# Two transformer layers with cross-attention: a quarter of the probability transposes through VectorE and DRAM, and cross-attention steps laid out anew

## The chip, the cores and the metric

The kernel runs on all 8 NeuronCores of one Trainium2 chip, each with its own eighth of the batch and with no exchange between cores. The metric is the device time in microseconds of the slowest core. Engines are named as in the profile: PE is TensorE, DVE VectorE, ACT ScalarE, POOL GpSimd, SP the engine that issues DMAs.

## The reference

x has 64 sequences of 128 rows and 128 features; the context has 64 x 77 rows of 96 features. Two layers follow one another, each of three parts with a residual sum:

```
x = attention(norm1(x), norm1(x), Wq1, Wk1, Wv1, Wo1, bo1) + x     # self, 128 keys
x = attention(norm2(x), context,  Wq2, Wk2, Wv2, Wo2, bo2) + x     # cross, 77 keys
h, gate = split(norm3(x) @ Wff1 + bff1);  x = (h * gelu(gate)) @ Wff2 + bff2 + x
attention: 16 heads of 64: softmax(q k^T / 8) v, heads joined (1024), @ Wo + bo
```

All is float32. The norms have gains and shifts.

## The kernel before

A core holds B = 8 sequences ("batches"). For each head the product A = Wk^T Wq is made once (items "p"), then W = A times the keys' rows (items "w"), so that scores are rows times W (`make_scores`). Products that need accuracy are three matmuls of a high and a low part (`three`, L505 to L507). Values are items "v" (two halves of eight heads), items "x" are transposed and normed rows, items "a" the feed-forward products.

The unit of work is four heads of one batch (HG = 4); a batch has UPB = 4 units, a phase (self or cross) 32, a layer two phases and the feed-forward part, and PERIOD = 73 steps lie between two layers' starts. Each engine's program is written as one loop over the same steps S, in order, and semaphores join them. In step S:

- PE (L696 to L730): scores of unit S into one of two PSUM banks, one item (`plan.first`), transposes of the probabilities of unit S-3 (`turn_probs`, L640, four of 128x128 or 128x77 into tr_ps), where S-4 is the last unit of a batch the weighing of the values (`weigh_values`, L657, 16 matmuls), where S-5 is the last the projection with Wo (`project`, L670, 8 matmuls in two halves), then further items (`plan.rest`, `plan.late`).
- DVE (L895 to L960): row maxima of unit S (L902), low parts of items, the reciprocal of the sums of unit S-1 (L926), the copies of both weighed halves from ot_ps to ot (L934), V copies (L830), residual sums (L863), row statistics.
- ACT (L787 to L801): exponentials of unit S-1 (L774), high part of the first item, copy of the transposes from tr_ps into the ring pt (L785), high parts of the other items.
- POOL: multiplies the probabilities of unit S-1 by the reciprocals (L492), norm statistics, splits of weights into high and low parts.
- SP (L380 to L427): issues all loads in a fixed order, each behind the wait for what frees its buffer, and the stores of the result.

A step number within a layer modulo 4 tells the kind of step: weighing falls on 3, projection on 0. `Plan` (L84 to L162) holds in which step each item is made: `CROSS_W_AT` (L46) for W of cross-attention, the counts in L115 for W of self-attention, L137 for V. In cross-attention W products of the second group are made during batches 0 to 3; batches 4 to 7 have none.

## Time and profile before

| | us |
|---|---|
| median of 3 runs (452.33 to 452.59) | 452.55 |
| the profiled execution | 452.26 |
| its span, slowest core (the eight: 449.2 to 450.5) | 450.5 |
| PE busy | 438.4 |
| ACT busy | 332.3 |
| DVE busy | 320.3 |
| POOL busy | 171.4 |

The span runs from the first to the last instruction in the profile, 1.8 us less than the execution's own time. Busy time of PE counts a matmul to the end of its pipeline, so neighbours overlap; in the chain of waits each piece counts only as far as it moves the chain on. All cores ran at the full granted TensorE clock.

### The profile page before, as it was taken

To read this page: it belongs to the slowest core of one execution; us is meant where nothing else is said; L and a number is where in the kernel's file an instruction comes from. 1 tells how busy PE (TensorE), PEld (TensorE's weight loads), DVE (VectorE), ACT (ScalarE), POOL (GpSimd) and SP (SyncE) were. 2 spreads that over 40 slices of the span, in tenths; PEclk is the share of its full clock that TensorE was granted. 3 is DMA by queue.
4 is the path that set the end of the run, shared out by engine and by line. 5 is a ranking of instruction groups with operands and counts; after the bars stand their busy time and mean duration, and the time that the engine had idled before them with its cause. 6 is when DMAs were issued, how large, how long until landed. Compare 5 with 4: busy or idle time off the path is not lost.

```text
span 450.5 us, 10660 instructions; the slowest of 8 cores (449.2 to 450.5 us)
## 1 busy us (share of the span) xinstructions
PE 438.4 (97%) x3702; PEld 392.4 (87%) x3702; DVE 320.3 (71%) x780; ACT 332.3 (74%) x1343; POOL 171.4 (38%) x220
## 2 busy tenths in 40 slices
PE   8999999999999999999999999999999999999997
PEld 8878898888998997888988889898899899888897
DVE  3979687687767666765779776768876776676564
ACT  2787888778888877875368978787888788676722
POOL 2445643432324553431222545333423334434320
PEclk9999999999999999999999999999999999999999
DMA  7910000003001002000022000000100000000001
GB/s 202 265 37 0 2 2 1 0 3 95 1 10 39 2 2 95 1 1 2 1 83 82 1 2 1 1 1 2 49 1 2 1 2 2 0 2 1 1 1 48
DMA packets 4661, 11.81 MB, mean 26 GB/s; under 512 B 1344, under 2 KB 1856, under 8 KB 4608
## 3 DMA queue, kind: packets, MB, share of 16 engines
q1 hardware_dynamic: 4608, 11.13, 8.2%
q8 instruction: 30, 0.49, 0.4%
q14 instruction: 23, 0.19, 0.1%
HBM read 10.61 MB, written 0.52 MB: 25 GB/s over the span
## 4 chain that ended last, share of the span: by engine, by line
PE 86%; DVE 5%; ACT 5%; issue 2%; POOL 1%; ACTq 0%; POOLq 0%; DVEq 0%
PE ot_ps L657 13%; PE ot_ps L670 12%; PE tr_ps L640 11%; PE it_ps L505 9%; PE it_ps L507 8%; PE it_ps L506 8%; PE sc_ps L505 7%; PE sc_ps L506 5%; PE sc_ps L507 5%; ACT probs L774 3%; PE tr_ps L685 2%; PE ot_ps L685 2%; PE it_ps L525 1%; PE it_ps L563 1%; DVE xn L891 1%
## 5 line engine op out<-in xcount | busy, mean ns | idle before, releaser
L492 POOL TENSOR_TENSOR probs<-probs,rrec 128x308 f32<-128x308 f32 (+1 forms) x128 | 111.7, 873 | 213.2 <-DVE rrec L926 213.0
L774 ACT ACTIVATE probs<-sc_ps,nmax 128x128 f32<-128x128 f32 (+1 forms) x512 | 171.4, 357 | 6.4 <-DVE nmax L902 6.1
L774 ACT ACTIVATION_READ_ACCUMULATOR probs<-sc_ps,nmax 128x1 f32 x512 | 110.3, 215 | 0.0
L785 ACT COPY pt<-tr_ps 77x512 f32<-77x512 f32 (+1 forms) x128 | 75.7, 591 | 40.8 <-PE tr_ps L640 40.4
L821 DVE TENSOR_TENSOR w_lo<-it_ps,w_hi 128x312 fp32r<-128x312 f32 (+1 forms) x128 | 73.5, 584 | 28.8 <-ACT w_hi L748 27.4
L748 ACT CAST w_hi<-it_ps 128x312 fp32r<-128x312 f32 (+1 forms) x128 | 64.2, 506 | 30.8 <-PE it_ps L507 27.8
L902 DVE TENSOR_REDUCE nmax<-sc_ps 128x4 f32<-128x308 f32 (+1 forms) x128 | 73.5, 575 | 7.3 <-PE sc_ps L507 6.0
L640 PE MATMUL tr_ps<-ident,probs 128*128 128x128 f32 (+1 forms) x512 | 77.3, 273 | 0.2
L640 PEld LDWEIGHTS tr_ps<-ident,probs 128*128 128x128 f32 (+1 forms) x512 | 62.8, 143 | 8.5 <-issue 1.0
L657 PE MATMUL ot_ps<-pt,v_sb 128*64 128x128 f32 (+1 forms) x1024 | 63.0, 276 | 0.0
L670 PE MATMUL ot_ps<-wo_sb,ot 128*128 128x128 f32 x512 | 62.4, 275 | 0.0
L657 PEld LDWEIGHTS ot_ps<-pt,v_sb 128*64 128x64 f32 (+1 forms) x1024 | 55.2, 137 | 5.7 <-issue 5.7
L670 PEld LDWEIGHTS ot_ps<-wo_sb,ot 128*128 128x128 f32 x512 | 59.7, 192 | 0.0
L505 PE MATMUL sc_ps<-w_hi,xt_hi 128*128 128x312 f32 (+1 forms) x128 | 52.2, 408 | 4.6 <-ACT probs L774 3.8
L934 DVE COPY ot<-ot_ps 128x512 f32<-128x512 f32 x64 | 42.9, 685 | 11.1 <-PE ot_ps L657 10.6
L830 DVE COPY v_sb<-it_ps 128x512 f32<-128x512 f32 (+1 forms) x64 | 43.4, 681 | 3.0 <-PE it_ps L507 1.6
L506 PE MATMUL sc_ps<-w_lo,xt_hi 128*128 128x312 f32 (+1 forms) x128 | 45.0, 352 | 0.0
L507 PE MATMUL sc_ps<-w_hi,xt_lo 128*128 128x312 f32 (+1 forms) x128 | 44.9, 351 | 0.0
L505 PE MATMUL it_ps<-xt_hi,a_hi 128*128 128x256 f32 x128 | 38.5, 301 | 2.0 <-DVE xt_lo L854 0.9
L507 PE MATMUL it_ps<-xt_hi,a_lo 128*128 128x256 f32 x128 | 36.1, 282 | 0.0
L506 PE MATMUL it_ps<-xt_lo,a_hi 128*128 128x256 f32 x128 | 36.0, 281 | 0.0
L505 PEld LDWEIGHTS sc_ps<-w_hi,xt_hi 128*128 128x128 f32 x128 | 24.1, 189 | 13.4 <-ACT probs L774 6.1
(96 smaller groups left out, 699.3 us busy)
## 6 DMA issues: line engine op xcount, KB each, us to landing
raw<-in_wqk SPq DMA_DIRECT2D x4, 512.0 KB, 5.4
wo_sb<-in_wo SPq DMA_DIRECT2D x4, 512.0 KB, 7.4
raw<-in_wqk SPq DMA_DIRECT2D x4, 448.0 KB, 7.8
hid<-in_wv SPq DMA_DIRECT2D x2, 512.0 KB, 6.7
raw<-in_w SPq DMA_DIRECT2D x2, 512.0 KB, 4.0
hid<-in_wv SPq DMA_DIRECT2D x2, 384.0 KB, 6.8
f_sb<-in_w SPq DMA_DIRECT2D x1, 512.0 KB, 12.3
bo_bc<-in_bo SPq DMA_DIRECT2D x1, 384.0 KB, 10.2
```

The lines of the kernel that those rows point to most:

```text
L492: nc.gpsimd.tensor_tensor(pr, pr, rrec[:, k % PRING, :].unsqueeze(2).to_broadcast([P, HG, J]), ALU.mult).then_inc(probs_normed, 1)
L505: nc.tensor.matmul(out_, l_hi, r_hi, start=True, stop=False)
L506: nc.tensor.matmul(out_, l_hi, r_lo, start=False, stop=False)
L507: return nc.tensor.matmul(out_, l_lo, r_hi, start=False, stop=True)
L640: ins = nc.tensor.transpose(tr_ps[0:J, t * P:(t + 1) * P], probs[:, k % PRING, t, 0:J], ident[:])
L657: ins = nc.tensor.matmul(ot_ps[half][DH * (h % 2):DH * (h % 2) + DH, col:col + P], v_sb[0:J, ab % VRING, h * DH:(h + 1) * DH], pt[0:J, u % ...
L670: ins = nc.tensor.matmul(y_ps[:, 0:P], ot[:, half, ch, :], wo_sb[:, n, c, :], start=(c == 0), stop=(c == CHUNKS - 1))
L748: nc.scalar.copy(w_hi[:, w_slot(g), cols], src[:, 0:ph.HI * ph.GJ]).then_inc(item_hi_s, 1)
L774: ins = nc.scalar.activation(probs[:, k % PRING, t, 0:ph.J], sc_ps[k % 2][:, t * ph.JP:t * ph.JP + ph.J], ACT.Exp, bias=nmax[:, k % PRING, ...
L785: nc.scalar.copy(pt[0:J, k % TRING, :], tr_ps[0:J, :]).then_inc(pt_s, 1)
L821: nc.vector.tensor_tensor(w_lo[:, w_slot(g), cols], src[:, 0:ph.HI * ph.GJ], w_hi[:, w_slot(g), cols].bitcast(F32), ALU.subtract).then_inc ...
L902: nc.vector.tensor_reduce(nmax[:, k % PRING, :], sc_ps[k % 2][:, 0:HG * ph.JP].rearrange("p (h j) -> p h j", h=HG)[:, :, 0:ph.J], AX.X, AL ...
```

## The change

1. Of the four units of a batch the first (BY_SQUARES = 1) is no longer transposed by PE and copied by ACT. DVE transposes its 32x32 squares within SBUF (`turn_squares`, in step S-3 of the unit, into sq). SP stores the squares in a DRAM scratch `turns` (256 KB in self-, 192 KB in cross-attention), waits until they are there, and loads them back, each row of squares to its key partitions of `pt_sq`, in four or three DMAs of rows of 512 bytes (`move_squares`). The weighing waits for these (`moved`) and reads its first four heads from pt_sq, [keys, 4 squares, 32 queries].
2. SP's loads are issued from within the same loop over steps as these moves, in step order.
3. The ring pt has three units in place of five.
4. The weighed half 0 is copied by ACT, half 1 by DVE (`copy_weighed`); each has its own semaphore.
5. In cross-attention, except for the last batch, the projection's half 1 is made one step after half 0, and the residual sum with it (`in_two_steps`).
6. In cross-attention both V halves are made in the same step, the third after the weighing; W products of the second group and one of self-attention's are spread differently over the steps.

```diff
+BY_SQUARES = 1
+BY_PE = UPB - BY_SQUARES
...
-VRING, PRING, TRING = 2, 4, 5
+VRING, PRING = 2, 4
+SQUARE, SQUARES = 32, 4
...
-              2 * [2] + 2 * [5] + 2 * [6] + 3 * [9] + 3 * [10] + 2 * [13] + 2 * [14])
+              [2, 3, 4, 4, 5, 5, 6, 7, 8, 8, 9, 9, 10, 11, 12, 13])
...
-                for s, count in enumerate((0, 0, 3, 1, 0, 2, 2, 0)):
+                for s, count in enumerate((0, 0, 3, 1, 0, 1, 2, 1)):
...
-                        late = half if n or b % 2 else 0
+                        late = 1 if n else half if b % 2 else 0
...
+def in_two_steps(n, b):
+    return n == 1 and b < B - 1
...
-        pt = sb("pt", [P, TRING, HG * P])
+        pt = sb("pt", [P, BY_PE, HG * P])
+        sq = sb("sq", [P, SQUARES, BY_SQUARES * HG, SQUARE])
+        pt_sq = sb("pt_sq", [P, SQUARES, BY_SQUARES * HG, SQUARE])
...
+        def turned_by_pe(k):
+            return k // UPB * BY_PE + max(0, k % UPB + 1 - BY_SQUARES)
+        def wait_probs_free(engine, k):
+            if k % UPB < BY_SQUARES:
+                engine.wait_ge(squares_turned, k // UPB * BY_SQUARES + k % UPB + 1)
+            else:
+                engine.wait_ge(turned, turned_by_pe(k))
+        def moved_by(ab):
+            return 16 * sum(PHASES[bb // B % 2].squares for bb in range(ab + 1))
...
+        def copy_weighed(engine, copy, ab, half):
+            engine.wait_ge(pv, 2 * ab + HALF_NO[half] + 1)
+            if ab:
+                engine.wait_ge(y_half, 2 * (ab - 1) + half + 1)
+            copy(ot[:, half, :, :], ot_ps[half][:].rearrange("p (c n) -> p c n", n=P)).then_inc(ot_s[half], 1)
+        HALF_NO = (0, 1)
...
-            for L in range(LAYERS):
-                sp.wait_ge(item_made, done("p", L, 0, 1, 1))
-                load_raw(L, 1, 0)
-                load_raw(L, 1, 1)
-                splits_done(("wv", L, 0, 1))
-                if L:
-                    sp.wait_ge(ff_y, L * B)
-                load_wv(L, 1)
-                if L:
-                    sp.wait_ge(y_half, 2 * att_batch(L, 0, 0))
-                    load_wo(L, 1)
-                sp.wait_ge(item_made, done("p", L, 1, 1, 1))
-                sp.dma_start(raw_f, w1[L]).then_inc(f1_in, 16)
-                if L + 1 < LAYERS:
-                    splits_done(("wv", L, 1, 1))
-                    load_wv(L + 1, 0)
-                    sp.wait_ge(y_half, 2 * att_batch(L, 1, 0))
-                    load_wo(L + 1, 0)
-                    splits_done(("f1", L, 0, 1))
-                    load_raw(L + 1, 0, 0)
-                    load_raw(L + 1, 0, 1)
+            def move_squares(L, n, b):
+                ab = att_batch(L, n, b)
+                sp.wait_ge(squares_turned, (ab + 1) * BY_SQUARES)
+                squares = PHASES[n].squares
+                if ab:
+                    sp.wait_ge(moved, moved_by(ab - 1))
+                sp.dma_start(turns[:, 0:squares], sq[:, 0:squares].rearrange("p j h c -> p j (h c)")).then_inc(stored, 16)
+                sp.wait_ge(stored, 16 * (ab + 1))
+                if ab:
+                    sp.wait_ge(pv, 2 * ab)
+                for j in range(squares):
+                    rows = min(SQUARE, (PHASES[n].J - j * SQUARE + 15) // 16 * 16)
+                    sp.dma_start(pt_sq[j * SQUARE:j * SQUARE + rows].rearrange("c i h x -> c i (h x)"),
+                                 turns[:, j].rearrange("(i c) x -> c i x", i=SQUARES)[0:rows]).then_inc(moved, 16)
+            for S in STEPS:
+                L, T = divmod(S, PERIOD)
+                if L < LAYERS and S >= 0:
+                    if T == 0:
+                        sp.wait_ge(item_made, done("p", L, 0, 1, 1))
+                        load_raw(L, 1, 0)
+                        load_raw(L, 1, 1)
+                    if T == 2:
+                        splits_done(("wv", L, 0, 1))
+                        if L:
+                            sp.wait_ge(ff_y, L * B)
+                        load_wv(L, 1)
+                    if T == 3 and L:
+                        sp.wait_ge(y_half, 2 * att_batch(L, 0, 0))
+                        load_wo(L, 1)
+                    if T == 28:
+                        sp.wait_ge(item_made, done("p", L, 1, 1, 1))
+                        sp.dma_start(raw_f, w1[L]).then_inc(f1_in, 16)
+                    if T == 28 and L + 1 < LAYERS:
+                        splits_done(("wv", L, 1, 1))
+                        load_wv(L + 1, 0)
+                    if T == UNITS + 12 and L + 1 < LAYERS:
+                        sp.wait_ge(y_half, 2 * att_batch(L, 1, 0))
+                        load_wo(L + 1, 0)
+                    if T == UNITS + 19 and L + 1 < LAYERS:
+                        splits_done(("f1", L, 0, 1))
+                        load_raw(L + 1, 0, 0)
+                        load_raw(L + 1, 0, 1)
+                unit = unit_at(S - T_LAG)
+                if unit and unit[3] == BY_SQUARES - 1:
+                    move_squares(*unit[:3])
...
-                if k:
-                    pe.wait_ge(pt_s, k)
+                if turned_by_pe(k) > 1:
+                    pe.wait_ge(pt_s, turned_by_pe(k) - 1)
...
-                pe.wait_ge(pt_s, k + 1)
-                pe.wait_ge(ot_s, 2 * ab)
+                pe.wait_ge(pt_s, turned_by_pe(k))
+                for half in range(2):
+                    pe.wait_ge(ot_s[half], ab)
...
                 for half in range(2):
+                    if half == 0:
+                        pe.wait_ge(moved, moved_by(ab))
                     for h in range(half * HEADS // 2, (half + 1) * HEADS // 2):
-                        u, t, col = k - UPB + 1 + h // HG, h % HG, h % (HEADS // 2) // 2 * P
+                        u, t, col = h // HG, h % HG, h % (HEADS // 2) // 2 * P
+                        turned_h = pt_sq[0:J, :, h, :] if u < BY_SQUARES else pt[0:J, u - BY_SQUARES, t * P:(t + 1) * P]
                         ins = nc.tensor.matmul(ot_ps[half][DH * (h % 2):DH * (h % 2) + DH, col:col + P],
-                                               v_sb[0:J, ab % VRING, h * DH:(h + 1) * DH],
-                                               pt[0:J, u % TRING, t * P:(t + 1) * P], start=True, stop=True)
+                                               v_sb[0:J, ab % VRING, h * DH:(h + 1) * DH], turned_h, start=True, stop=True)
                     ins.then_inc(pv, 1)
...
+            def project(L, n, b, q, k, halves=range(2)):
...
-                for half in range(2):
-                    pe.wait_ge(ot_s, 2 * ab + half + 1)
+                for half in halves:
+                    pe.wait_ge(ot_s[half], ab + 1)
...
-                if unit:
+                if unit and unit[3] >= BY_SQUARES:
                     turn_probs(*unit)
...
-                    project(*unit)
+                    project(*unit, range(1 if in_two_steps(*unit[1:3]) else 2))
+                halved = unit_at(S - Y_LAG - 1)
+                if halved and halved[3] == UPB - 1 and in_two_steps(*halved[1:3]):
+                    project(*halved, (1,))
...
-                    act.wait_ge(turned, k - PRING + 1)
+                    wait_probs_free(act, k - PRING)
...
-                act.wait_ge(turned, k + 1)
-                if k >= TRING:
-                    act.wait_ge(pv, (k - TRING) // 2 + 1)
-                nc.scalar.copy(pt[0:J, k % TRING, :], tr_ps[0:J, :]).then_inc(pt_s, 1)
+                act.wait_ge(turned, turned_by_pe(k))
+                if k >= UPB:
+                    act.wait_ge(pv, 2 * att_batch(L, n, b))
+                nc.scalar.copy(pt[0:J, q - BY_SQUARES, :], tr_ps[0:J, :]).then_inc(pt_s, 1)
...
-                if unit:
+                if unit and unit[3] >= BY_SQUARES:
                     copy_turned(*unit)
-                for it in plan.late.get(S - 1, []) + plan.rest.get(S, []):
+                unit = unit_at(S - PV_LAG)
+                late = plan.late.get(S - 1, []) + plan.rest.get(S, [])
+                if unit and unit[3] == UPB - 1:
+                    copy_weighed(act, nc.scalar.copy, att_batch(*unit[:3]), 0)
+                for it in late:
                     item_hi(it)
...
+            def turn_squares(L, n, b, q, k):
+                ab, squares = att_batch(L, n, b), PHASES[n].squares
+                dve.wait_ge(probs_normed, k + 1)
+                if q == 0 and ab:
+                    dve.wait_ge(stored, 16 * ab)
+                nc.vector.transpose(sq[:, 0:squares, HG * q:HG * (q + 1), :].rearrange("p j t c -> p t j c"),
+                                    probs[:, k % PRING, :, 0:squares * SQUARE].rearrange("p t (j c) -> p t j c", c=SQUARE)
+                                    ).then_inc(squares_turned, 1)
...
+                unit = unit_at(S - T_LAG)
+                if unit and unit[3] < BY_SQUARES:
+                    turn_squares(*unit)
                 unit = unit_at(S - PV_LAG)
                 if unit and unit[3] == UPB - 1:
-                    ab = att_batch(*unit[:3])
-                    for half in range(2):
-                        dve.wait_ge(pv, 2 * ab + half + 1)
-                        if ab:
-                            dve.wait_ge(y_half, 2 * (ab - 1) + half + 1)
-                        nc.vector.tensor_copy(ot[:, half, :, :], ot_ps[half][:].rearrange("p (c n) -> p c n", n=P)).then_inc(ot_s, 1)
+                    copy_weighed(dve, nc.vector.tensor_copy, att_batch(*unit[:3]), 1)
                 unit = unit_at(S - Y_LAG)
-                last_rows = unit and unit[3] == UPB - 1
+                last_rows = unit and unit[3] == UPB - 1 and not in_two_steps(*unit[1:3])
+                if not last_rows:
+                    unit = unit_at(S - Y_LAG - 1)
+                    last_rows = unit and unit[3] == UPB - 1 and in_two_steps(*unit[1:3])
```

## Rows read from the trace of the kernel before

**Rows 1.** The page's busy time by engine: busy us, share of span, instructions

```profile
PE 438.4 (97%) x3702; PEld 392.4 (87%) x3702; DVE 320.3 (71%) x780; ACT 332.3 (74%) x1343; POOL 171.4 (38%) x220
```

**Rows 2.** The page's granted TensorE clock in 40 slices, 9 is full

```profile
PEclk9999999999999999999999999999999999999999
```

**Rows 3.** The page's chain that ended last, shares by engine

```profile
PE 86%; DVE 5%; ACT 5%; issue 2%; POOL 1%; ACTq 0%; POOLq 0%; DVEq 0%
```

**Rows 4.** Waits of TensorE: total us, times, longest us

```profile
PE sc_ps L505 <- ACT probs L774: 3.8, 10, 0.7
```

**Rows 5.** Groups by form: busy us, mean ns, then idle before and its releaser

```profile
L934 DVE COPY ot<-ot_ps 128x512 f32<-128x512 f32 x64 | 42.9, 685 | 11.1 <-PE ot_ps L657 10.6
L640 PE MATMUL tr_ps<-ident,probs 128*128 128x128 f32 x256 | 38.6, 273 | 0.2
...
L785 ACT COPY pt<-tr_ps 128x512 f32<-128x512 f32 x64 | 38.2, 596 | 13.2 <-PE tr_ps L640 12.9
...
L854 DVE TENSOR_TENSOR xt_lo<-xn,xt_hi 128x512 fp32r<-128x512 f32 x6 | 4.2, 692 | 4.5 <-ACT xt_hi L753 4.5
```

**Rows 6.** Stretches: length, busy PE, PEld, DVE, ACT, POOL, clock, DMA share, GB/s

```profile
10.00:50.60 40.60, 38.99 (x296) 33.82 (x296) 34.50 (x70) 32.04 (x119) 20.97 (x26) 1.00 0.33 91
63.23:76.50 13.27, 13.15 (x111) 11.58 (x112) 10.47 (x27) 10.09 (x42) 5.74 (x7) 1.00 0.01 2
128.98:140.49 11.51, 11.16 (x100) 10.06 (x102) 8.70 (x28) 8.76 (x42) 4.00 (x6) 1.00 0.15 48
...
171.80:181.22 9.42, 9.09 (x85) 7.93 (x86) 5.82 (x19) 7.00 (x38) 3.88 (x6) 1.00 0.15 57
...
211.44:240.30 28.86, 27.96 (x256) 26.34 (x255) 23.19 (x61) 14.44 (x36) 4.77 (x9) 1.00 0.14 46
```

**Rows 7.** Chain that ended last in order of time, one cross batch: start, us, what

```profile
171.36 0.44 PE tr_ps L640 x4
171.80 1.90 PE ot_ps L657 x32
...
174.77 1.79 PE ot_ps L670 x16
...
177.00 0.23 PE it_ps L505
...
178.65 1.11 ACT probs L774 x7
...
180.03 0.41 PE sc_ps L505
```

**Rows 8.** Timeline of a cross-attention step: start, us, engine, line, operation

```profile
170.68 0.39 PE L505 MATMUL sc_ps<-w_hi,xt_hi 128*128 128x312 f32 x1 [0.42 <-DVE v_sb L830]
...
170.89 0.34 ACT L774 ACTIVATE probs<-sc_ps,nmax 128x77 f32<-128x77 f32 x1
...
171.40 0.48 DVE L902 TENSOR_REDUCE nmax<-sc_ps 128x4 f32<-128x308 f32 x1 [0.65 <-PE sc_ps L507]
...
172.10 0.61 ACT L785 COPY pt<-tr_ps 77x512 f32<-77x512 f32 x1
172.27 0.18 DVE L926 RECIPROCAL rrec<-rsum 128x4 f32<-128x4 f32 x1 [0.39 <-ACT probs L774]
```

**Rows 9.** The page's DMA issues: KB each, median us to landing

```profile
raw<-in_w SPq DMA_DIRECT2D x2, 512.0 KB, 4.0
...
x<-in_x SPq DMA_DIRECT2D x2, 128.0 KB, 5.0
...
out_y<-x SPq DMA_DIRECT2D x1, 256.0 KB, 2.0
```

**Rows 10.** SP's queue in order of time: start, us, line, what

```profile
104.23 0.35 SPq L409 DMA_DIRECT2D raw<-in_w  x1
...
168.24 0.80 SPq L366 DMA_DIRECT2D raw<-in_wqk  x2
```

More of the change, by code:

```diff
@@ L60, in __init__ @@
         self.w_items = HEADS // heads_per_item
+        self.squares = -(-keys // SQUARE)
 SELF = Attention(0, 2, P, P, 2)
@@ L213, in residual_no, with block_kernel @@
     return (L * 3 + n) * B + b
-def block_kernel(nc, x_in, ctx_in, wqk, wv, wo, bo, par, w1, w2, out):
+def block_kernel(nc, x_in, ctx_in, wqk, wv, wo, bo, par, w1, w2, turns, out):
     plan = Plan()
@@ L319, in block_kernel @@
         scores, nmax_s, exps, recips, probs_normed = sem("scores"), sem("nmax_s"), sem("exps"), sem("recips"), sem("probs_normed")
-        turned, pt_s = sem("turned"), sem("pt_s")
-        pv, ot_s, y_half = sem("pv"), sem("ot_s"), sem("y_half")
+        turned, pt_s, squares_turned, stored, moved = sem("turned"), sem("pt_s"), sem("squares_turned"), sem("stored"), sem("moved")
+        pv, y_half = sem("pv"), sem("y_half")
+        ot_s = [sem(f"ot_s{i}") for i in range(2)]
         gate, gelu, ff_y = sem("gate"), sem("gelu"), sem("ff_y")
@@ L633, in turn_probs @@
                 pe.wait_ge(probs_normed, k + 1)
-                if L and n == 0 and b == 0 and q == 0:
+                if L and n == 0 and b == 0 and q == BY_SQUARES:
                     pe.wait_ge(resid, residual_no(L - 1, 2, B - 1) + 1)
-                if k:
-                    pe.wait_ge(pt_s, k)
+                if turned_by_pe(k) > 1:
+                    pe.wait_ge(pt_s, turned_by_pe(k) - 1)
                 for t in range(HG):
@@ L678, in ff_project @@
                     if b < FG:
-                        pe.wait_ge(*((pt_s, (L + 1) * LAYER_UNITS) if b == 0 else (ot_s, (L + 1) * LAYER_UNITS // 2)))
+                        pe.wait_ge(*((pt_s, turned_by_pe((L + 1) * LAYER_UNITS - 1)) if b == 0 else (ot_s[1], (L + 1) * 2 * B)))
                     else:
```

4 lines of the change are left out of this document (2 added, 2 removed).

## The prediction

> **What bounds the kernel now.** I read the engines' busy times first: TensorE 97% of the span, ScalarE 74%, VectorE 71% [rows 1], at the full granted clock [rows 2]. So matmul time that goes is time that goes, unless another engine's chain is close behind. The chain that ended last says how close: 86% PE, 5% each for VectorE and ScalarE, 2% issue [rows 3]. The waits of TensorE name one repeated stall: scores (L505) waited for the exponentials (L774) ten times, 3.8 us together [rows 4]. By stretches, from one weighing of values to the next: a self-attention batch takes about 13.3 us with 0.1 us of PE idle, a cross-attention batch that also makes W products about 11.5, one without W products 9.42, of which 0.33 is idle [rows 6]. Two stretches are not TensorE's: the start (10 to 50.6 us, 1.6 idle) and, slightly, the layer's end [rows 6].
>
> In cross-attention without W the chain in order of time shows the place of the stall: four transposes 0.44 us, weighing 1.90, projection 1.79, one V half 0.23 x 3; then the chain leaves TensorE for the exponentials (1.11 us, from 178.65) and returns at 180.03 [rows 7]. ScalarE's program is in order: the exponentials of a unit stand behind the copy of the transposes of the step before, so from the end of a step's transposes to the scores two steps on at least a copy (0.59 [rows 5]) and four exponentials (about 1.3) must pass, 1.9 us, and there TensorE has too little work between: one scores, one V half, one set of transposes, 0.44 + 0.69 + 0.44 = 1.6.
>
> **Step 1, transposes that leave TensorE.** Of four units of a batch the first is no longer transposed there: 2 layers x 2 phases x 8 batches = 32 units x 0.44 us [rows 7] = 14.1 us. The busy time of the group (38.6 us [rows 5], and as much again for the 77-column shape) would give a quarter of 77 = 19 us, but it counts overlapping tails; the chain's pieces are the price on the path. Where another engine sets the end, it is not gained: the first batch of each layer and half of the next, three batches in all, half of 0.44 lost each, 0.7. Left: 13.4 us.
>
> **Step 2, the stall in cross-attention.** The projection's second half (0.9 us) moves one step on, both V halves stand in the same step after it. I followed one batch by the durations above: step lengths on TensorE become weigh 0.52 + 1.90, project 0.52 + 0.44 + 0.90, project 1.86 again, V 0.52 + 0.44 + 1.40 = 2.36, in sum 8.5 us (0.52 is a scores with its start-up). ScalarE needs four times 1.21 for exponentials (170.89 to the copy at 172.10 [rows 8]), three copies of 0.59 and one of 0.60, 7.2 us. Counted from the weighing step's scores: the weighed half is ready at 1.67 and copied by 2.27; the exponentials of that step's scores, whose maxima are there at 1.2 (171.88 less 170.68 [rows 8]), follow by 3.5, and the bank is wanted at 4.28, 0.8 later. The next exponentials stand behind a copy that ends at 4.12 and end at 5.35, wanted at 6.14. The last copy ends 0.5 us ahead of the weighing. The ring of turned units shrinks from five to three, so the first copy of a batch waits for the weighing of the batch before, over at 2.42, a whole microsecond before that copy's input is there. So the stall goes: 9.42 - 9.09 idle = 0.33 [rows 6], and the first scores after it costs 0.41 instead of 0.15 [rows 7]; of these 0.6 I take 0.45. There are eight such windows (four in each layer, 162.36 to 200.46 and 381.42 to 419.52): 3.6 us. What is late next there is ScalarE, at 7.2 of 8.5.
>
> **Step 3, work put on other engines.** ScalarE loses 32 copies of 0.596 and gets 32 copies of the weighed half, same 128x512 from PSUM: nothing. It now waits for the weighing's first half before the next exponentials, which start 0.95 us later than they could and still have the 0.8 us named. At the layer's end the cast of the ff rows stands behind that copy; the projection it could delay has 0.5 us over. VectorE loses 32 of its 64 copies of 685 ns and gets 32 block transposes. No row shows one; the nearest is a 128x512 SBUF to SBUF operation, 692 ns [rows 5], so 0.69 for self and 0.55 for the 384 columns of cross (between that and 0.48 for 308 [rows 8]): nothing in sum. Bounds 0.48 and twice 0.69; it is on a path only through step 4.
>
> The Trainium skill, in "VectorE: DVE Perf Modes", section "Rules for kernel authors", speaks against this: a 128x128 transpose belongs on TensorE where PSUM will do as destination, and the section "The three transpose paths" gives 311 ns for the vector engine's blocks of one 128x128 bf16 against 390. Four of them would be, as an estimate by that page, 1.24 us where I take 0.55. No run here shows it; the trace puts TensorE's at 0.11 us a piece on the path.
>
> **Step 4, the new round trip.** Squares leave VectorE, SP issues a store of 192 or 256 KB to DRAM, waits, issues three or four loads of 64 KB, and TensorE's weighing waits for them four steps after. Behind that wait stands everything of TensorE. Price of the trip: a 256 KB store landed in 2.0 us from issue, the quickest 512 KB load in 4.0, a 128 KB load in 5.0 in the crowded start [rows 9]. An issue takes SP 0.4 us [rows 10]. For a 64 KB load alone I take 2.2 (nearer the store of like size than the crowded start). Trip in cross: 0.1 + 2.0 + 0.1 + 2 x 0.4 + 2.2 = 5.2, in self 5.6; upper bound with 5.0 for each transfer 11.3 us. Time there is: the reciprocal ahead of the block transpose ends at 172.45, 1.8 us after scores began at 170.68 [rows 8]; plus 0.55 is 2.3; the weighing is one batch and 0.5 us after those scores: 8.5 + 0.5 - 2.3 = 6.7 us in cross without W, 9.2 with W, 11.0 in self. So it is hidden, by 1.5 us where it is tightest.
>
> Lower bound of its cost nothing. SP's own queue: its loads now stand between these moves. w1 and wv (104.23 before) move behind the squares of a self batch, at most 6 us later, and are wanted 18 steps on; wo and wv of layer 1 are issued ahead of its first squares. One collides: the next layer's two wqk halves, 1 MB, issued at 168.24 [rows 10], end about 5.4 us later, just as the squares of cross batch 4 are stored at 173. I charge 0.5 us. Strided reads of 32-column pieces, more semaphore waits and W products in new steps: 0.5, bounds 0 and 2.
>
> **The sum.** 13.4 + 3.6 - 0.5 - 0.5 = 16.0 us. The profiled execution took 452.26 us (span 450.5 and 1.8 around it), 0.3 under the median of 452.55; 452.55 - 16.0 = 436.5 us.
>
> **Rivals.** (a) *The round trip is late in the short batches and the kernel slower.* Mechanism: a batch cannot be shorter than trip + 1.8 us. With a trip of 9.3 us the ten short cross batches take 11.1 instead of 8.5, 26 us, and the time is 436.5 + 26 = 463. It costs 10 us for each us of trip over 6.7; the gain is gone at 8.3. For it: 5.0 us for 128 KB [rows 9], and two accesses to memory one after the other while eight cores do the same. Against: 2.0 us for stores that eight cores also made together. Chance 0.12. The Trainium skill ("DMA: Bandwidth & Descriptors", section "Latency and other measured facts") puts an HBM access at 0.2 us on average and 2 us at high load; no row here shows an access by itself. (b) *Trip of 7.0 to 8.2 us*: at 7.5, 8 us lost, 444.5. Chance 0.15. (c) *ScalarE and VectorE take over in self-attention*, where they are busy 10.1 to 10.5 of 13.3 us: TensorE's 0.44 is only half gained in 24 batches, 5 us, and 441.5. Chance 0.13. (d) *The moving operand from pt_sq, 32-column pieces, takes twice its 0.119 us* (1.90 / 16): 128 matmuls, 15 us, so 451.5, no change. The scores read W in pieces already, of whole 77 or 128 columns, without loss. Chance 0.04.
>
> **How the numbers follow.** Forecast 0.56, own range 432.5 to 440. (a) 0.12, (b) 0.15, (c) 0.13, (d) 0.04. The low end adds the charges back (1.0) and the rest of the 12 us of PE idle in part: 431.5. High end 451: above it lies most of (a) alone. A measurement of this kernel tells 0.2%, 0.9 us, from no change: faster 0.84, within 0.04, slower 0.12.
>
> **What would show it.** In the trace after: transposes x384 at 0.11 us on the chain; cross batches without W at 8.5 us from weighing to weighing and the wait of scores for exponentials gone (step 2), self batches at 12.8 (step 1); block transpose of 0.55 to 0.7 us (step 3); loads of pt_sq landing over 1 us ahead of the weighing (step 4). I am wrong if weighing waits for DMA in batch after batch, or if self batches keep 13.3 us with ScalarE or VectorE on the chain.

## The result

The changed kernel took 435.52 us (median of 4 runs, 434.61 to 437.20), the one before 452.57 in the same jobs: ratio 0.963, 95% interval 0.960 to 0.966. Forecast were 436.5 us, range 431.5 to 451. The profiled execution took 434.61 us, its span is 432.8 against 450.5. Medians and ranges here and below are of executions in the chip's faster state; left out are one of the run with the old projection (492.10 us, the clock of one die at 0.82 to 0.88) and two of the run with two units by squares (494.29 and 495.85 us).

The page of the changed kernel: busy time by engine, granted clock, and the chain that ended last, as in [rows 1 to 3]:

```profile
PE 420.8 (97%) x3574; PEld 377.8 (87%) x3574; DVE 313.7 (72%) x780; ACT 333.0 (77%) x1343; POOL 171.1 (40%) x220
...
PEclk9999999999999999999999999999999999999999
...
PE 86%; DVE 5%; DMA 3%; ACT 3%; issue 1%; SPq 1%; POOL 1%; DVEq 0%
```

TensorE has 128 instructions less. ScalarE has as many as before, and its busy time is nearly the same (333.0 against 332.3 us); its part of the chain fell from 5 to 3%. New on the chain is DMA with 3%: of it 2% is the load of x at the start, the rest a single round trip of squares.

Stretches of the changed kernel, columns as in [rows 6]: a self-attention batch, the stretch from the last self batch to the first cross batch, and a cross batch without W products:

```profile
61.91:74.74 12.83, 12.68 (x106) 11.18 (x108) 10.26 (x27) 10.02 (x38) 5.76 (x7) 1.00 0.14 42
125.19:137.98 12.79, 11.82 (x102) 10.40 (x104) 9.71 (x30) 9.44 (x44) 3.99 (x6) 1.00 0.09 31
166.43:174.78 8.35, 8.35 (x81) 7.51 (x82) 5.58 (x19) 7.21 (x39) 3.61 (x7) 1.00 0.41 155
```

Against [rows 6]: 13.27 became 12.83, 11.51 became 12.79 with 0.97 us of PE idle, 9.42 with 0.33 idle became 8.35 with none. Of TensorE's waits of scores for exponentials [rows 4] four are left:

```profile
PE sc_ps L560 <- ACT probs L835: 2.3, 4, 0.7
```

All four lie at the start of the two layers (26.9, 28.8, 237.6 and 239.5 us), where the kernel before has four as well; the six in cross batches without W are gone. Taking the start of every weighing in both profiles, the distances give this account from the start to the last of the 32 weighings:

| stretches | us saved | of it 0.44 a batch |
|---|---|---|
| start to the first weighing | 0.46 | 2 x 0.44, half of it lost |
| 14 in self-attention | 6.6 | 14 x 0.44, and 0.12 more in each of four (cause not traced) |
| between the layers | 0.88 | 2 x 0.44 |
| 6 in cross-attention with W (three a layer) | 0.9 | 6 x 0.44 = 2.6, so 1.7 lost |
| 8 in cross-attention without W | 8.7 | 8 x 0.44 = 3.5, so 5.1 more |
| last of each layer | 0 | the last batch's squares lie in the stretch before |

In sum 17.5 us, of the 17.7 by which the spans differ.

### The profile page after: what moved, and what is told of

Same layout as the page of the kernel before. It is cut to its first block, busy times and chain, and to the rows that moved or that the text cites. A ratio compares the mean times of both kernels' runs of the same rounds, so it can differ in the third digit from the quotient of the medians.

```text
span 432.8 us, 10613 instructions; the slowest of 8 cores (431.4 to 432.8 us)
## 1 busy us (share of the span) xinstructions
PE 420.8 (97%) x3574; PEld 377.8 (87%) x3574; DVE 313.7 (72%) x780; ACT 333.0 (77%) x1343; POOL 171.1 (40%) x220
## 4 chain that ended last, share of the span: by engine, by line
PE 86%; DVE 5%; DMA 3%; ACT 3%; issue 1%; SPq 1%; POOL 1%; DVEq 0%
PE ot_ps L716 14%; PE ot_ps L728 13%; PE it_ps L560 9%; PE tr_ps L695 9%; PE it_ps L562 8%; PE it_ps L561 8%; PE sc_ps L560 7%; PE sc_ps L561 6%; PE sc_ps L562 6%; PE tr_ps L743 2%; DMA x<-in_x 2%; PE ot_ps L743 2%; PE it_ps L618 1%; ACT probs L835 1%; PE it_ps L580 1%
## 5 line engine op out<-in xcount | busy, mean ns | idle before, releaser
L846 ACT COPY pt<-tr_ps 128x512 f32<-128x512 f32 (+1 forms) x96 | 56.9, 593 | 18.3 <-PE tr_ps L695 17.3
L728 PE MATMUL ot_ps<-wo_sb,ot 128*128 128x128 f32 x512 | 64.7, 275 | 0.0
L728 PEld LDWEIGHTS ot_ps<-wo_sb,ot 128*128 128x128 f32 x512 | 60.8, 192 | 0.0
L695 PE MATMUL tr_ps<-ident,probs 128*128 128x128 f32 (+1 forms) x384 | 57.7, 272 | 0.0
L695 PEld LDWEIGHTS tr_ps<-ident,probs 128*128 128x128 f32 (+1 forms) x384 | 47.7, 143 | 4.9
L716 PE MATMUL ot_ps<-pt,v_sb 128*64 128x128 f32 (+1 forms) x768 | 47.4, 273 | 0.0
L716 PEld LDWEIGHTS ot_ps<-pt,v_sb 128*64 128x64 f32 (+1 forms) x768 | 43.1, 137 | 0.0
L394 ACT COPY ot<-ot_ps 128x512 f32<-128x512 f32 x32 | 18.7, 585 | 14.7 <-PE ot_ps L716 14.7
```

What stands on the lines that cost most here:

```text
L695: ins = nc.tensor.transpose(tr_ps[0:J, t * P:(t + 1) * P], probs[:, k % PRING, t, 0:J], ident[:])
L716: ins = nc.tensor.matmul(ot_ps[half][DH * (h % 2):DH * (h % 2) + DH, col:col + P], v_sb[0:J, ab % VRING, h * DH:(h + 1) * DH], turned_h, s ...
L728: ins = nc.tensor.matmul(y_ps[:, 0:P], ot[:, half, ch, :], wo_sb[:, n, c, :], start=(c == 0), stop=(c == CHUNKS - 1))
L846: nc.scalar.copy(pt[0:J, q - BY_SQUARES, :], tr_ps[0:J, :]).then_inc(pt_s, 1)
```

## Where the two surprises are

Two kinds of stretch moved otherwise than forecast: the cross batches without W gained more, and the stretch from the last self batch to the first cross batch lost. The chain that ended last in order of time (start, us, what) for a cross batch without W of the changed kernel, beside [rows 7]:

```profile
166.43 1.90 PE ot_ps L716 x32
...
169.40 0.89 PE ot_ps L728 x8
...
171.17 0.89 PE ot_ps L728 x8
...
172.50 0.24 PE it_ps L560
...
173.21 0.44 PE tr_ps L695 x4
173.65 0.24 PE it_ps L560
...
174.34 0.15 PE sc_ps L560
```

It never leaves TensorE. The scores at 174.34 cost 0.15 where those behind the stall cost 0.41 [rows 7]: not only the idle 0.33 is gone, the start-up after it too.

The same view of the stretch that grew, in the same kernel:

```profile
128.59 1.79 PE ot_ps L728 x16
130.38 0.14 PE it_ps L560
...
130.84 0.43 ACT w_hi L809
...
131.30 0.04 DVE w_lo L886
131.33 0.36 issue
131.70 0.29 DVE x L928
...
133.08 1.03 POOL rstd L505
...
135.29 0.33 DVE xn L966
135.62 0.39 DVE nmax L977
136.01 0.40 DVE w_lo L886
136.41 0.04 issue
136.45 0.66 PE it_ps L618 x4
```

Behind the projection (128.59) TensorE now makes a W product that was not in this step before (130.38, the second 4 in CROSS_W_AT). VectorE's program has that product's low part ahead of the residual sum L928, and so the sum starts at 131.70, 1.3 us after the projection was over. From the sum on everything is a chain to the rows of the next group: statistics, the power on GpSimd, xn, and TensorE waits 1.0 us for the transposes of L618. In addition this stretch has two W products more than before (0.87 us), which later stretches have less; that part cancels. What is lost is the rest: 11.51 - 0.44 + 0.87 would be 11.94, and it takes 12.79, so 0.85 us in each layer.

## The experiments

The jobs' runs of the kernel before had medians of 452.4 to 452.6 us.

**The squares alone.** The new layout undone, squares and ScalarE's copy left:

```diff
-              [2, 3, 4, 4, 5, 5, 6, 7, 8, 8, 9, 9, 10, 11, 12, 13])
+              2 * [2] + 2 * [5] + 2 * [6] + 3 * [9] + 3 * [10] + 2 * [13] + 2 * [14])
...
-                for s, count in enumerate((0, 0, 3, 1, 0, 1, 2, 1)):
+                for s, count in enumerate((0, 0, 3, 1, 0, 2, 2, 0)):
...
-                        late = 1 if n else half if b % 2 else 0
+                        late = half if n or b % 2 else 0
...
-    return n == 1 and b < B - 1
+    return False
```

> The squares through DRAM and the halves' copies stay, the layout is the old one: projection in one step, V halves, W of self- and of cross-attention where they were. Theory (the two parts add up): a cross batch without W keeps the stall and takes 9.42 - 0.44 = 9.0 us instead of 8.35, the stretch from the last self batch to the first cross batch falls back by 0.86 us per layer beside its W products; 435.5 + 8 x 0.64 - 1.7 = 438.9 us. Rival (the stall went because the transposes and the copy behind them went, not by the layout): short batches at 8.4 us, 433.8 us.

Measured 439.27 us (438.69 to 439.58), ratio 0.970 (0.967 to 0.973). Short cross batches took 8.93 to 9.00 us (one a layer 9.33, see below), and TensorE's waits (total us, times, longest) show the ten of [rows 4] again:

```profile
PE sc_ps L560 <- ACT probs L835: 4.3, 10, 0.7
...
PE it_ps L618 <- DVE w_lo L886: 0.8, 2, 0.4
```

The theory held within 0.4 us: the squares are worth 13.2 us by themselves, the stall went with the layout, and the wait of L618 is 0.4 in each layer without it, 1.0 with it. One stretch in each layer, from the first to the second cross batch, gained nothing by the squares alone (11.40 against 11.37 us): there the projection waits 0.2 us for VectorE's copy of the weighed half, and with the layout the stretch has its 0.44.

**The layout alone.** Four units by TensorE, ring of five:

```diff
-BY_SQUARES = 1
+BY_SQUARES = 0
...
-        pt = sb("pt", [P, BY_PE, HG * P])
+        pt = sb("pt", [P, 5, HG * P])
...
-                if k >= UPB:
-                    act.wait_ge(pv, 2 * att_batch(L, n, b))
+                if k >= 5:
+                    act.wait_ge(pv, (k - 5) // 2 + 1)
...
```

> All four units of a batch are transposed on TensorE and copied by ScalarE into a ring of five, no squares, no DRAM; the new layout of cross-attention and ScalarE's copy of the weighed half 0 stay. Theory: every batch is 0.44 us longer than in the changed kernel, short cross batches 8.8 us, 435.5 + 14.1 = 449.6 us. Rival (ScalarE, with one copy more than in either kernel, 7.8 of 8.8 us, is late for the scores): short cross batches at 9.4 us, 454 us, the layout worth nothing without the squares.

Measured 448.76 us (448.52 to 449.38), ratio 0.991 (0.988 to 0.994). The 28 distances between weighings that hold one batch's first transposes are 0.41 to 0.57 us longer than in the changed kernel, the one between the layers, which holds two, 0.87, the last of each layer 0.03; short batches take 8.77. So 3.7 us from the layout and 13.2 from the squares (both against the 452.50 us of the kernel before in that job) make 16.9 of the 17.05 measured: the parts add up, and ScalarE is not late even with one copy more.

**Which part of the layout removes the stall.** First the projection back in one step:

```diff
-    return n == 1 and b < B - 1
+    return False
```

> Changed kernel with the projection of cross-attention in one step, V halves and W products as in the changed kernel. Theory (the stall stood between the transposes of step 1 and the scores of step 3 modulo 4, and both V halves in between plus 0.9 us of projection fill it; V alone adds 0.7 us to a gap of 1.6 against 1.9 to 2.1 needed): the scores do not wait, short batches stay at 8.35 to 8.45 us, 435.5 to 436.5 us. Rival (the second half of the projection is what fills it): short batches 8.9 us, 440 us.

Measured 435.70 us (435.20 to 436.23), ratio 0.963 (0.962 to 0.965). Short batches stay at 8.33 to 8.35, one at 8.51; one stretch with W products in each layer is 0.33 longer. Then, with the projection in two steps, the V halves back apart:

```diff
-                        late = 1 if n else half if b % 2 else 0
+                        late = half if n or b % 2 else 0
```

> Changed kernel with the V halves of cross-attention in two steps as before, the projection in two steps. Theory (with 0.9 us of projection behind the transposes of step 1 the gap is 0.9 + 0.44 + 0.70 + 0.44 = 2.5 us against 2.1 needed): no stall either, 435.5 to 436.5 us, so that either edit alone would do. Rival (V in one step is what fills it): short batches 8.9 us and waits of scores for exponentials, 440 us.

Measured 437.37 us (436.82 to 437.46), ratio 0.967 (0.965 to 0.968). Short batches take 8.62 to 8.73 (one a layer 9.05, the one that holds the row transposes of the feed-forward part and takes 8.73 in the changed kernel), and one of them 9.56 behind a wait for pt_sq. TensorE's waits:

```profile
PE sc_ps L560 <- ACT probs L835: 2.3, 4, 0.7
PE ot_ps L716 <- ACT pt L846: 2.2, 9, 0.3
```

The scores no longer wait in these batches, as expected (the four waits left are those of the changed kernel, at the starts of the layers). Instead the weighing waits up to 0.3 us for ScalarE's last copy. Each of the two edits alone takes the stall of the scores away; only both V halves together also give the copy its time. Undoing V costs 0.3 in each short batch, undoing the projection nothing there, undoing both 0.6 (squares alone, above). But V apart also shortens the stretch that grew by 0.61 us in each layer (12.80 to 12.19; L618 waits 0.5 in place of 1.0), and costs 0.32 two stretches later. So V in one step loses something where the phases meet and gains more behind it; V apart in the first cross batch alone was not tried.

**W products one by one.** All of cross-attention's second group back in pairs:

```diff
-              [2, 3, 4, 4, 5, 5, 6, 7, 8, 8, 9, 9, 10, 11, 12, 13])
+              2 * [2] + 2 * [5] + 2 * [6] + 3 * [9] + 3 * [10] + 2 * [13] + 2 * [14])
```

> Changed kernel with the W products of cross-attention's second group where they were before (pairs in steps 2, 5, 6, three in 9 and 10, pairs in 13 and 14). Theory: the W product made behind the projection in step 4 holds back VectorE's residual sum, and with it norms and row transposes of step 6; without it the wait of L618 falls from 1.0 to 0.3 us or less in each layer, 435.5 - 1.5 = 434.0 us. Rival (W one by one saves stalls elsewhere, worth as much): 435.5 us or more, with new waits in steps 9 to 14.

Measured 437.70 us (436.81 to 438.32), ratio 0.966 (0.963 to 0.969): the rival in its time. In the second layer the four stretches from the last self batch's own on differ by +0.42, -1.45, +0.74 and +1.24, in sum +0.95. The wait of L618 is gone, but six waits of V halves for low parts of W, 2.5 us, came in its place, and in the slowest core's first layer a wait of 0.9 for pt_sq. The first two of a layer's three stand ahead of the steps 9 to 14 that the rival named. Only the one product moved:

```diff
-              [2, 3, 4, 4, 5, 5, 6, 7, 8, 8, 9, 9, 10, 11, 12, 13])
+              [2, 2, 3, 4, 5, 5, 6, 7, 8, 8, 9, 9, 10, 11, 12, 13])
```

> Changed kernel, one W product moved from step 4 to step 2, so that none is made behind the projection in step 4; the others stay one by one. Theory: the wait of L618 falls from 1.0 us to 0.3 or less per layer, 434.0 us, no new wait. Rival (the wait comes from the bank that the V halves and a W product of step 6 take before the transposes, whatever step 4 does): L618 still waits 1.0 us, 435.5 us.

Measured 436.20 us (434.45 to 438.69), ratio 0.963 (0.959 to 0.968), which says nothing on 1 us. In the trace the mechanism shows: in each layer the stretch ahead is 0.87 us longer and the one that had grown 1.27 shorter, so 0.4 gained, half of what I expected. TensorE's waits:

```profile
PE it_ps L618 <- DVE w_lo L886: 0.8, 2, 0.4
PE it_ps L560 <- DVE w_lo L886: 0.4, 2, 0.2
```

The moved product itself is 0.43 us (three matmuls of 0.14 on the chain). Without it the second stretch is 0.84 shorter: all of the 0.85 that it had lost, so the residual sum behind that product's low part is the cause. And the first is 0.44 longer by a new stall, which the theory had excluded: a V half waits for the low part of the product in its new step (0.2 us idle at 124.17, and its first matmul then costs 0.46 where the next cost 0.23).

The slowest core (core 1) lost the gain, and more, elsewhere: its batch 4 came 1.86 us and batch 5 another 1.59 us late. Chain of that core, then stretches of it (columns as in [rows 6]):

```profile
167.39 4.53 DMA turns<-sq
...
172.79 3.17 DMA pt_sq<-turns
176.09 2.42 PE ot_ps L716 x32
...
180.34 0.76 PE tr_ps L695 x4
```

```profile
166.00:172.00 6.00, 6.00 (x66) 5.83 (x67) 3.47 (x11) 5.54 (x29) 2.10 (x3) 1.00 0.52 165
172.00:176.00 4.00, 2.29 (x14) 1.56 (x12) 3.76 (x16) 2.35 (x13) 1.88 (x3) 1.00 0.18 41
176.00:182.00 6.00, 5.91 (x53) 5.60 (x54) 2.49 (x5) 2.70 (x11) 0.70 (x1) 0.72 0.21 63
182.00:188.00 6.00, 6.00 (x61) 5.36 (x62) 4.79 (x13) 5.44 (x28) 3.80 (x5) 1.00 0.02 2
```

The store of the squares took 4.5 us until its end was seen (2.0 is usual), with the 1 MB of the next layer's wqk halves issued 3.9 us ahead of it. TensorE stood idle for 1.7 of 4 us, and then the granted clock was 0.72 over 6 us, part of them at the lower of its two levels (1.2 GHz): transposes of 0.76 where 0.44 is usual. The stall of 1.8 us cost 3.4. In the same kernel core 7 waited 1.3 us at that place, the other six cores not at all.

**The trip made longer.** The store is issued again, each time after the one before has landed:

```diff
+                for again in range(1):
+                    sp.wait_ge(stored, 16 * (2 * ab + again + 1))
+                    sp.dma_start(turns[:, 0:squares], sq[:, 0:squares].rearrange("p j h c -> p j (h c)")).then_inc(stored, 16)
-                sp.wait_ge(stored, 16 * (ab + 1))
+                sp.wait_ge(stored, 16 * 2 * (ab + 1))
...
-                    dve.wait_ge(stored, 16 * ab)
+                    dve.wait_ge(stored, 16 * 2 * ab)
```

> Changed kernel, the squares are stored to DRAM twice, one store after the other, before they are loaded back: 2.0 us more of round trip. Theory (a batch cannot be shorter than the trip and 1.8 us): the trip is 4.9 us in short cross batches and 5.4 in self, becomes 6.9 and 7.4; short batches go from 8.35 to 8.7 us at most, all others stay: 435.5 to 438.5 us. Rival (the trip is already on the path, or the traffic costs by itself): 2 us in each of some 10 batches or more, 450 us and above.

Measured 447.53 us (444.87 to 448.76), ratio 0.987 (0.983 to 0.991). With two more stores (range(2), counts by 3):

> Changed kernel, the squares are stored three times in a row before they are loaded: 4.0 us more of round trip, 8.8 in cross-attention. Theory: short cross batches at 8.8 + 1.8 = 10.6 us instead of 8.35, ten of them, 22 us more; cross batches with W at the edge, self-attention unchanged at 12.8: 458 us. Rival (no such bound, queue or engines hide it): under 445 us.

Measured 480.49 us (479.16 to 484.32), ratio 1.064 (1.058 to 1.069). TensorE's wait for pt_sq and the page's granted clock over 40 slices, first with one store more:

```profile
PE ot_ps L719 <- DMA pt_sq<-turns: 9.5, 9, 2.6
```

```profile
PEclk9999999999999999899999999999999999979999
```

Then the same two views with two stores more:

```profile
PE ot_ps L719 <- DMA pt_sq<-turns: 29.3, 15, 3.5
```

```profile
PEclk9998999999999979989999999999999989797999
```

The bound is there, and with one store more most self-attention batches keep their lengths within 0.02 us, so the doubled traffic alone costs nothing; but the stretch to the last self batch of the first layer, 10.5 us long, waited on four cores, and with two stores more that stretch waited in both layers on all cores. But my price was too low by far: 2 us more cost 12 where at most 3 were expected, 4 us cost 45 where 22 were. With one store more the cores' spans lie between 435.1 and 447.0 us: two cores lose only 3 us, the slowest waited nine times, up to 2.6 us. So the trips scatter by microseconds from batch to batch and core to core, and what a core loses is the waits and, after some of them, the clock (mean granted clock of the slowest core 0.988, and with two stores more 0.957 to 0.978 on all).

**Two units by squares:**

```diff
-BY_SQUARES = 1
+BY_SQUARES = 2
```

> Changed kernel with the first two units of each batch by squares instead of one: one move of twice the size, a step later, three steps ahead of the weighing. Theory: TensorE saves another 14.1 us, but the trip of a move of twice the size, some 7 us, has one step less: 9.3 + 0.5 - 2.3 = 7.5 us in self-attention (fits), about 4.5 in short cross batches (8.35 x 3/4 + 0.5 - 2.3), so these grow to 10.5 us: 435.5 - 7 (self) + 20 = 448 us. Rival (the trip of twice the size is hardly longer and VectorE takes it): 425 us.

Measured 489.48 us (483.81 to 490.27), ratio 1.076 (1.067 to 1.085). A move of twice the size has one step less; a 512 KB store landed after 2.6 us and the 128 KB loads after 2.9. TensorE's waits:

```profile
PE ot_ps L716 <- DMA pt_sq<-turns: 42.5, 23, 4.1
```

Twenty-three of 32 weighings wait, self-attention's among them, which I expected to fit. The direction was right and the size not. The mean clock of the slowest core was 0.944 (the eight: 0.937 to 0.957), so again waits and clock come together. Of the two forms tried, only the one with one unit fits the step lengths.

**Both halves copied by VectorE**, as before the change:

```diff
-                    copy_weighed(act, nc.scalar.copy, att_batch(*unit[:3]), 0)
+                    pass
...
-                    copy_weighed(dve, nc.vector.tensor_copy, att_batch(*unit[:3]), 1)
+                    for half in range(2):
+                        copy_weighed(dve, nc.vector.tensor_copy, att_batch(*unit[:3]), half)
```

> Changed kernel with both weighed halves copied by VectorE as before, none by ScalarE. Theory (the copy was moved to even out the engines; ScalarE has 0.8 us to spare on the path and VectorE more): nothing to 1 us either way, 435.5 us. Rival (VectorE with block transpose and both copies is late with the second half, or holds back the row maxima): short cross batches 0.5 us longer, 440 us.

Measured 437.35 us (436.70 to 437.61), ratio 0.967 (0.965 to 0.968). In the second layer three stretches are 0.15 to 0.31 longer, 0.6 in sum, and the others not; the median over the cores shows the same in both layers. The slowest core adds a wait of 1.7 us for pt_sq in the first layer, and a lower clock after it. Of the short batches only the third of a layer is longer (9.05 in place of 8.73), the other three are not. So the copy on ScalarE is worth some 1.2 us; the rest of the difference is a wait that other kernels here get too, and whether this edit makes it likelier is open.

**The wqk halves apart.** One behind the loads of batch 4's squares, one behind those of batch 5:

```diff
-                    if T == UNITS + 19 and L + 1 < LAYERS:
+                    if T == UNITS + 20 and L + 1 < LAYERS:
                         splits_done(("f1", L, 0, 1))
                         load_raw(L + 1, 0, 0)
+                    if T == UNITS + 24 and L + 1 < LAYERS:
                         load_raw(L + 1, 0, 1)
```

> Changed kernel; the next layer's two wqk halves (1 MB) are no longer issued together ahead of the squares of cross batch 4 but one behind the loads of its squares and the other behind those of batch 5. Theory: the wait of the weighing of batch 4 for pt_sq, up to 1.8 us on single cores and with it a stretch at the lower clock, goes on every core; the slowest core then stands with the others, 434.3 us, and the runs lie closer together than 434.6 to 437.2. Rival (the late moves come from memory traffic of the other cores, not from this core's own load ahead in the queue): some core still waits 0.5 us or more for pt_sq in cross batches 3 to 5, 435.5 us.

Measured 435.05 us (434.49 to 435.10), ratio 0.961 (0.960 to 0.963). In the profile six of eight cores never wait for pt_sq, two wait once, 0.4 and 0.6 us; but the changed kernel's own profile looks alike (0.5 and 0.7 on two cores), and all four waits are at the first weighing. The long waits at batch 4 showed in variants only. The median is 0.5 under the changed kernel's, which the two intervals don't separate; the runs lie within 0.6 us where the changed kernel's spread over 2.6.

The stores themselves say more than the waits. In the first layer the store of batch 4's squares took 2.6 to 3.7 us until its end was seen on the eight cores of the changed kernel, and 1.9 us on all eight with the halves apart. The loads paid for part of that: those of batch 5's squares, with the second half issued right behind them, took up to 3.4 us (2.7 in the changed kernel) and landed as little as 0.3 us ahead of the weighing.

And the large load is not the only thing that holds such a store up. In the second layer nothing large is issued near batch 4, yet its store took 2.6 to 3.5 us on the eight cores of the changed kernel and no less (2.6 to 3.5) with the halves apart. SP's queue on the slowest core of the changed kernel, the store and the loads that wait for it (start, us, line, what):

```profile
378.00 0.34 SPq L435 DMA_DIRECT2D turns<-sq  x1
381.38 1.25 SPq L441 DMA_DIRECT2D pt_sq<-turns  x3
```

Among the DMA packets of the trace one of 16 KB, of the kind `instruction` (by its name a load of program code, not of data), starts 0.6 us after the issue and takes 1.4 us. The store's last packet ends 2.9 us after the issue, where that of the batch before ended after 1.5. Such an instruction packet lies there on all eight cores. The 81 cross-attention stores of the changed kernel with neither such a packet nor a large load in their time took 1.85 to 1.90 us. In the first layer both lie in the time of batch 4's store in the changed kernel, and neither does with the halves apart, so this run by itself does not divide the delay between them. The large load alone has an effect too: in the run with all W products in pairs seven cores had no instruction packet there, and their stores took 2.3 to 3.8 us. The longest of all (5.3 us, core 7 with one W product moved) had both. No run moved the instruction packets on purpose, so that they are a cause is inferred from the coincidence.

**The best of these together**, with the loads of w2 and the second Wo moved behind the first batch's squares:

```diff
-            sp.dma_start(f2_sb[:], w2).then_inc(f2_in, 16)
-            load_wo(0, 1)
...
+                    if T == 4 and L == 0:
+                        sp.dma_start(f2_sb[:], w2).then_inc(f2_in, 16)
+                        load_wo(0, 1)
...
```

> raw_split and w_early together, and the loads of w2 and of the second Wo, 1 MB wanted only much later, moved from the start to behind the squares of the first batch. Theory: 0.4 us per layer from the W product, 0.5 us from the first weighing's wait, 1.2 us from the wqk halves: 433.4 us. Rival (the wait for pt_sq is only moved to another place by each of these): 435.5 us.

Measured 434.73 us (434.31 to 435.75), ratio 0.961 (0.960 to 0.962): the lowest median of all, but 1.3 us above the expectation and not separated from the changed kernel's by the intervals. The W product gave its 0.4 us per layer again (+0.87 and -1.28), and no batch after the first waited on the slowest core (one did on core 3, 0.5 us in batch 5). The moved loads lost part of it: on that core the first weighing began at 38.72 instead of 36.79. Chain of the start, first of this kernel, then of the changed one:

```profile
29.07 2.31 DMA turns<-sq
...
32.71 5.87 DMA pt_sq<-turns
...
```

```profile
28.77 2.31 DMA turns<-sq
...
32.42 4.23 DMA pt_sq<-turns
36.79 1.97 PE ot_ps L716 x32
```

Large loads issued right behind the small ones seem to delay these as well: over the eight cores the last of the small loads landed 3.8 to 5.9 us after its issue, where in the changed kernel it was 3.4 to 4.5. The other seven cores' first weighings lie between 35.8 and 37.0. Loads issued some steps later were not tried.

## Why the prediction came out as it did

The time was 1.0 us below the forecast. The main mechanism was the forecast one, but two terms were off by more than that and nearly cancel, so part of the closeness is luck. By its steps:

- **Step 1** (13.4 us) was right in size: 0.41 to 0.47 us in 26 of the 28 distances that the run with the layout alone compares, 0.57 in two, and 13.2 us for the squares alone. In the table of stretches its part is 14.1. The start lost 0.4, where I had set aside 0.7 for three batches. On the slowest core a wait of 0.5 for the squares stands there; six cores have no such wait, and as starts differ by 1.5 us from core to core, the cause of the 0.4 is open.
- **Step 2** (3.6 us) was mis-sized: 5.1 us, short batches at 8.35 and not 8.5. I had counted 0.45 of the 0.6 that the idle and the start-up behind it made up, and it was 0.64 in each of the eight. The account of steps that I wrote held (releases in time, no stall), but it gave the projection's second half a part that the V halves alone play in these batches. The step lengths added up to 8.5 because each step had 0.52 for its scores; only the one behind the weighing costs 0.64, the other three 0.44.
- **Step 3** (nothing) was right: block transposes took 681 ns for 128x512 and 554 for 128x384 (0.69 and 0.55 foreseen), and ScalarE's busy time went from 332.3 to 333.0. The groups of the changed kernel:

```profile
L955 DVE STREAM_TRANSPOSE sq<-probs 128x512 f32<-128x512 f32 x16 | 10.9, 681 | 0.0
L955 DVE STREAM_TRANSPOSE sq<-probs 128x384 f32<-128x384 f32 x16 | 8.9, 554 | 0.0
```

The estimate from the Trainium skill ("VectorE: DVE Perf Modes", section "The three transpose paths"), 1.24 us for four transposes of 128x128, is not what the trace shows: one instruction over all four took 0.55 to 0.68.

- **Step 4** had the usual trip right and its scatter wrong. DMA issues of the changed kernel (columns as in [rows 9]), and, from the view of the tile, the landings of the loads of pt_sq:

```profile
pt_sq<-turns SPq DMA_DIRECT2D x96, 64.0 KB, 2.0
turns<-sq SPq DMA_DIRECT2D x16, 256.0 KB, 2.0
turns<-sq SPq DMA_DIRECT2D x16, 192.0 KB, 1.9
```

```profile
DMA to landing us min/median/max: 1.8/2.0/4.2
```

I had 2.0 for the store and 2.2 for a load. The trip of the squares weighed at 166.43 took 5.2 us, as forecast: from 159.50, the end of the block transpose, to 164.74, the last landing, of the 6.9 there are, so 1.7 us are over. But in batch 4 of each layer only 0.4 to 1.4 us are over on the eight cores, where I had said over 1 us. The collision that I priced at 0.5 us is one in place, and the large load is one of its causes (the instruction packets, the likely other one, had no term in the forecast). As a price it has another form: nothing on most cores and 1.8 us of wait plus 1.6 at the lower clock on an unlucky one, and the slowest core counts. The highest run of the changed kernel (437.20) has one core 1.8 us above the next at a mean clock of 0.996, as that unlucky core has; no trace of it was kept, so that it is the same event is likely, not shown. The Trainium skill gives 0.2 us on average to 2 us at high load for an HBM access ("DMA: Bandwidth & Descriptors", section "Latency and other measured facts"); no run here shows an access by itself, and the loads of pt_sq spread by more than that range, from 1.8 to 4.2 us. The upper bound of the trip, with 5.0 us for each transfer, adds up to 11.0 us in cross- and 11.4 in self-attention and not to 11.3; nothing hangs on it.
- **The charge of 0.5 us for W products in new steps** was the term that missed: 1.7 us, by the residual sum that waits behind a product's low part in VectorE's order. The run with that product moved shows it: 0.84 of the 0.85 us in each layer came back in that stretch. I had followed ScalarE through the batches without W and never VectorE's program through the step with the projection of the last self batch. This miss and that of step 2 nearly cancel: 1.5 us too little there, 1.2 too much here.
- **Rival (a)** is real, and its price was too low: forecast at 10 us for each us of trip over 6.7, gain gone at a trip of 8.3. Measured with 2 us more (6.8 to 7.4) 12 us, with 4 us more 45 us, the gain gone somewhere between. (b) did not come as the usual trip, only as single ones (8.6 us on core 1 with one W product moved), nor (c): self-attention gained all of its 0.44. (d) fell too: the matmuls that read pt_sq take 273 ns like those that read pt, and the weighing 1.90 us.

## What to carry to other kernels

Work can leave a bound engine over a DRAM round trip if there are several steps between its two ends, but the slack to plan with is that of the worst trip of the slowest core: one late trip costs its wait and at times a lower clock behind it. Large loads on the same queue belong not just ahead of such a trip, and by the weaker evidence here not just behind its small loads either; and small instruction packets may stand in its way where the kernel issues no load at all. And when an item moves to another step of a pipeline with fixed orders, follow it through every engine's order: what it displaced on VectorE (a residual sum at the head of a chain) cost twice the item, 0.85 us against 0.43.

## What the runs showed of the hardware

A 256 KB store to DRAM, a 192 KB one and a 64 KB load in 512-byte rows all landed 1.9 to 2.0 us after their issue in the median, and each issue held SP's queue for 0.30 to 0.43 us as a rule; a 512 KB store took 2.6. A 192 KB store took 1.85 to 1.90 us where nothing else was in flight, 2.6 to 3.5 with one 16 KB instruction packet in its time (layer 2, batch 4, all eight cores), 2.3 to 3.8 with a large load alone still under way (W products in pairs, batch 4, seven cores), and up to 5.3 with both (one W product moved, core 7). One block transpose over 128x512 float32 took as long as a plain operation of that size (681 against 692 ns [rows 5]). A moving operand in pieces of 32 columns cost TensorE nothing (273 ns a matmul either way). Whether the clock falls after a wait is not told by the wait's length alone: waits of 1.3, 1.7 and 1.8 us at batch 4 (cores 7 and 1 with one W product moved, core 3 with both copies on VectorE) were each followed by a stretch at the lower level, while the idle of 1.0 us ahead of L618 and one of 2.2 us ahead of the first weighing (core 7 of the last experiment) were followed by full clock. What tells them apart no run here shows.
